# Causal attention stage: first loads, fills and bias row rearranged, output projection placed later in the program

### What is the reference?

```python
x = x + _L0_attn_ref(_layernorm(x), ...)
x = x + _L0_ffn_ref(_layernorm(x), ...)
# x: (1, 2048, 128), 16 heads of 64
xn = _layernorm(x)
q, k, v = xn @ wq.T + bq, xn @ wk.T + bk, xn @ wv.T + bv      # per head
q, k = _rope(q, k)                                            # q * cos + rotate(q) * sin
scores = jnp.einsum('bhqd,bhkd->bhqk', q, k)
scores = jnp.where(causal, -jnp.inf, scores)
attn = softmax(scores / 8.0)
out = jnp.einsum('bhqk,bhkd->bhqd', attn, v)
x = x + (out.reshape(1, 2048, 1024) @ wo.T + bo)
x = x + _L1_ffn_ref(_layernorm(x), ...)
```

### Which lines change?

The block that added the bias row on VectorE is gone; GpSimd adds the row inside the attention stage, after its fills, and the first O waits for it. The key-side fills become two per pair parity (all ones, in place of zeros with one row of ones), and come after the query-side fills. TensorE, ScalarE and VectorE no longer wait at the top for all fills and loads; each wait stands at its first user. The rotary table is loaded in four parts, each with its semaphore, and the masks go through `outputs[:, 1]`. In the list, O is entered four units after its D was placed; it was entered two units after D was due.

```diff
-                        later += [(g + 4, ("D", step_of[h])), (g + 6, ("O", step_of[h]))]
+                        later.append((g + 4, ("D", step_of[h])))
...
-                    put(later.popleft()[1])
+                    piece = later.popleft()[1]
+                    put(piece)
+                    if piece[0] == "D":
+                        later.append((g + 4, ("O", piece[1])))
...
         load_w(0)
-        sp.dma_start(rotary[:, :, :], rotary_in).then_inc(loaded, 16)
-        sp.dma_start(part[:, 0:2 * P], masks_in).then_inc(loaded, 16)
+        load_rotary(0)
+        sp.dma_start(outputs[:, 1, 0:2 * P], masks_in).then_inc(loaded_masks, 16)
+        for b in range(1, BLOCKS):
+            load_rotary(b)
         load_w(1)
         load_o(0)
         load_o(1)
-        sp.wait_ge(primed, 1)
+        sp.wait_ge(q_filled, 2)
...
+            if t == 0 and m == 0:                         # find_maxima
+                pe.wait_ge(cast, 2)
...
+            if t == 0:                                    # total
+                pe.wait_ge(primed, 1)
...
+                if t < SLOTS:                             # score, u == 0
+                    pe.wait_ge(q_filled, 2)
+                if j == 0 and p < 2:
+                    pe.wait_ge(k_filled, 2 * p + 2)
...
-        pe.wait_ge(primed, 1)
-        pe.wait_ge(cast, 2)
-        pe.wait_ge(loaded, 32)
...
-        act.wait_ge(primed, 1)
...
-        pool.memset(k_both[DH:P, :, 0, 1, :].bitcast(F32), 0.0).then_inc(zeroed, 1)
-        pool.memset(k_both[0:DH, :, 1, 1, :].bitcast(F32), 0.0).then_inc(zeroed, 1)
-        pool.memset(k_both[DH:DH + 1, :, 0, 1, :].bitcast(F32), 1.0).then_inc(zeroed, 1)
-        pool.memset(k_both[0:1, :, 1, 1, :].bitcast(F32), 1.0).then_inc(zeroed, 1)
-        pool.memset(q_low[DH:P, :, 0, :].bitcast(F32), 0.0).then_inc(zeroed, 1)
-        pool.memset(q_low[0:DH, :, 1, :].bitcast(F32), 0.0).then_inc(zeroed, 1)
+        pool.memset(q_low[DH:P, :, 0, :].bitcast(F32), 0.0).then_inc(q_filled, 1)
+        pool.memset(q_low[0:DH, :, 1, :].bitcast(F32), 0.0).then_inc(q_filled, 1)
+        for p in range(2):
+            pool.memset(k_both[DH:P, p, 0, 1, :].bitcast(F32), 1.0).then_inc(k_filled, 1)
+            pool.memset(k_both[0:DH, p, 1, 1, :].bitcast(F32), 1.0).then_inc(k_filled, 1)
         pool.memset(zeros[:, :], 0.0)
         pool.memset(ones[:, :], 1.0).then_inc(primed, 1)
+        pool.tensor_tensor(x[:, :, :], x[:, :, :], out_row.unsqueeze(1).broadcast_to([P, TILES, E]),
+                           ALU.add).then_inc(row_added, 1)
...
+            dve.wait_ge(loaded_r[t % BLOCKS], 16)         # times_cosine
...
+            if t == 0:                                    # add_out
+                dve.wait_ge(row_added, 1)
...
-        dve.wait_ge(loaded, 32)
-        dve.wait_ge(cast, 2)
...
-        add_row(1)
```

More of the change, by code:

```diff
@@ L1039, in _, with causal_attention @@
                 turn_hidden(i - 1)
-def causal_attention(nc, ctx, x, xnT, pairs_in, pairs_out, rotary_in, masks_in, minus_identity, identity):
+def causal_attention(nc, ctx, x, xnT, pairs_in, pairs_out, rotary_in, masks_in, minus_identity, identity, out_row):
     def sb(name, shape, dt=F32):
@@ L1090, in causal_attention @@
     side = ps("side", [P, SIDES, QB])
-    loaded = sem("loaded")
+    loaded_masks = sem("loaded_masks")
+    loaded_r = [sem(f"loaded_r{b}") for b in range(BLOCKS)]
+    row_added = sem("row_added")
     loaded_w = [sem("loaded_w0"), sem("loaded_w1")]
     loaded_o = [sem("loaded_o0"), sem("loaded_o1")]
-    zeroed = sem("zeroed")
+    k_filled = sem("k_filled")
+    q_filled = sem("q_filled")
     primed = sem("primed")
@@ L1218, in arranged @@
                     put(searches.popleft()[0])
-        for _, piece in later:
+        while later:
+            piece = later.popleft()[1]
             put(piece)
+            if piece[0] == "D":
+                later.append((TOTAL, ("O", piece[1])))
         assert not rotations and not searches
@@ L1302, in move_maxima, with load_rotary @@
                              aux[4 * h:4 * h + 4, :].bitcast(F32)).then_inc(aux_moved[t % 2], 16)
+        def load_rotary(b):
+            cols = slice(b * QB, (b + 1) * QB)
+            sp.dma_start(rotary[:, :, cols], rotary_in[:, :, cols]).then_inc(loaded_r[b], 16)
         load_w(0)
-        sp.dma_start(rotary[:, :, :], rotary_in).then_inc(loaded, 16)
-        sp.dma_start(part[:, 0:2 * P], masks_in).then_inc(loaded, 16)
+        load_rotary(0)
+        sp.dma_start(outputs[:, 1, 0:2 * P], masks_in).then_inc(loaded_masks, 16)
+        for b in range(1, BLOCKS):
+            load_rotary(b)
         load_w(1)
@@ L1535, in _ @@
         act.preload_act_table_set(LOG_EXP_SET)
-        act.wait_ge(loaded, 32)
-        act.activation(masks[:, :], part[:, 0:2 * P], ACT.Copy).then_inc(cast, 1)
         act.activation(identity_b[:, :], identity[:, :], ACT.Copy).then_inc(cast, 1)
-        act.wait_ge(primed, 1)
+        act.wait_ge(loaded_masks, 16)
+        act.activation(masks[:, :], outputs[:, 1, 0:2 * P], ACT.Copy).then_inc(cast, 1)
         open_pieces, scored = deque(), 0
@@ L1558, in _ @@
     def _(pool):
-        pool.memset(k_both[DH:P, :, 0, 1, :].bitcast(F32), 0.0).then_inc(zeroed, 1)
-        pool.wait_ge(zeroed, 1)
-        pool.memset(k_both[0:DH, :, 1, 1, :].bitcast(F32), 0.0).then_inc(zeroed, 1)
-        pool.wait_ge(zeroed, 2)
-        pool.memset(k_both[DH:DH + 1, :, 0, 1, :].bitcast(F32), 1.0).then_inc(zeroed, 1)
-        pool.wait_ge(zeroed, 3)
-        pool.memset(k_both[0:1, :, 1, 1, :].bitcast(F32), 1.0).then_inc(zeroed, 1)
-        pool.wait_ge(zeroed, 4)
-        pool.memset(q_low[DH:P, :, 0, :].bitcast(F32), 0.0).then_inc(zeroed, 1)
-        pool.wait_ge(zeroed, 5)
-        pool.memset(q_low[0:DH, :, 1, :].bitcast(F32), 0.0).then_inc(zeroed, 1)
-        pool.wait_ge(zeroed, 6)
+        pool.memset(q_low[DH:P, :, 0, :].bitcast(F32), 0.0).then_inc(q_filled, 1)
+        pool.memset(q_low[0:DH, :, 1, :].bitcast(F32), 0.0).then_inc(q_filled, 1)
+        pool.wait_ge(q_filled, 2)
+        for p in range(2):
+            if p:
+                pool.wait_ge(k_filled, 2)
+            pool.memset(k_both[DH:P, p, 0, 1, :].bitcast(F32), 1.0).then_inc(k_filled, 1)
+            pool.memset(k_both[0:DH, p, 1, 1, :].bitcast(F32), 1.0).then_inc(k_filled, 1)
+        pool.wait_ge(k_filled, 4)
         pool.memset(zeros[:, :], 0.0)
@@ L1573, in _ @@
         pool.wait_ge(primed, 1)
+        pool.tensor_tensor(x[:, :, :], x[:, :, :], out_row.unsqueeze(1).broadcast_to([P, TILES, E]),
+                           ALU.add).then_inc(row_added, 1)
+        pool.wait_ge(row_added, 1)
         for g in range(TOTAL):
@@ L1820, in run @@
             layer_norm(nc, stage, x, xnT, identity, "ln2")
-        add_row(1)
         with ExitStack() as stage:
-            causal_attention(nc, stage, x, xnT, causal_in, causal_out, rotary_in, masks_in, minus_identity, identity)
+            causal_attention(nc, stage, x, xnT, causal_in, causal_out, rotary_in, masks_in, minus_identity, identity,
+                             bias_rows[:, 1, :])
         with ExitStack() as stage:
```

### What does the profiler show before the change?

How to read it: one execution, slowest core, us unless ns; L and a number is a source line. 1 busy time by engine, 2 the same in 40 slices (tenths; PEclk the granted TensorE clock), 3 DMA queues, 4 the chain that set the end, 5 groups by cost and what they waited for, 6 DMA issues and landing times. The chain is left out here.

```text
span 2924.1 us, 28967 instructions
## 1 busy us (share of the span) xinstructions
PE 2528.5 (86%) x10104; PEld 1203.2 (41%) x10104; DVE 1815.5 (62%) x2560; ACT 1896.3 (65%) x1277; POOL 1778.8 (61%) x806
## 2 busy tenths in 40 slices
PE   3789999998999998998986547899999998989997
PEld 2434343433434343433332333444444444545443
DVE  6767676767767677766653754656555555546542
ACT  0699999999999999999998221233333333333333
POOL 0277777777777777777777232254546555545654
PEclk7899999999999999999998667899999999999998
DMA  4222121231221212212100012313122212212200
GB/s 137 53 48 67 35 78 36 46 81 35 64 51 39 77 35 49 71 40 67 23 12 1 8 54 55 70 33 72 41 53 50 55 39 55 50 43 46 54 12 19
DMA packets 86369, 143.01 MB, mean 49 GB/s; under 512 B 15170, under 2 KB 20802, under 8 KB 86098
## 3 DMA queue, kind: packets, MB, share of 16 engines
q1 hardware_dynamic: 86226, 141.17, 20.0%
HBM read 37.68 MB, written 27.28 MB: 22 GB/s over the span
## 5 line engine op out<-in xcount | busy, mean ns | idle before, releaser
L498 POOL TENSOR_TENSOR da_sums<-da_sums,da_weights 128x1024 f32<-128x1024 f32 x448 | 1069.3, 2387 | 171.4 <-ACT da_weights L473 134.4
L578 DVE TENSOR_SCALAR da_weights<-da_scores 128x1024 f32<-128x1024 f32 x512 | 624.6, 1220 | 371.9 <-PE da_scores L419 369.2
L1485 ACT ACTIVATE ca_weights<-ca_scores 128x512 f32<-128x512 f32 (+3 forms) x640 | 309.8, 532 | 672.6 <-PE ca_scores L1440 399.5
L1590 POOL TENSOR_TENSOR ca_sums<-ca_sums,ca_weights 128x1024 f32<-128x1024 f32 (+3 forms) x264 | 520.0, 1970 | 331.2 <-ACT ca_weights L1485 326.5
L434 PE MATMUL da_mixed<-da_weights,da_values 128*64 128x512 f32 x2048 | 593.9, 663 | 144.3 <-ACT da_weights L473 144.3
L418 PE MATMUL da_scores<-da_q_high,da_k_both 128*128 128x512 f32 x1024 | 517.7, 506 | 9.3 <-DMA da_q_low<-da_aux 5.7
L463 ACT ACTIVATE da_weights<-da_weights 128x4096 f32<-128x4096 f32 x128 | 456.4, 3614 | 102.2 <-DVE da_weights L578 101.9
L1640 DVE TENSOR_REDUCE ca_maxima<-ca_found 128x1 f32<-128x512 f32 (+3 forms) x640 | 368.3, 606 | 187.8 <-PE ca_found L1369 122.0
L471 ACT ACTIVATE da_weights<-da_weights,da_eps 128x4096 f32<-128x4096 f32 (+1 forms) x96 | 464.8, 4842 | 0.4
L473 ACT ACTIVATE da_weights<-da_weights 128x4096 f32<-128x4096 f32 (+1 forms) x96 | 457.0, 4760 | 9.1 <-ACT da_weights L471 0.4
L419 PE MATMUL da_scores<-da_q_low,da_k_both 128*128 128x512 f32 x1024 | 418.1, 408 | 0.0
(11 more groups left out here) (166 smaller groups left out, 2496.9 us busy)
## 6 DMA issues: line engine op xcount, KB each, us to landing
k_store<-da_top SPq DMA_DIRECT2D x128, 128.0 KB
da_k_both<-k_store SPq DMA_DIRECT2D x32, 512.0 KB
da_q_high<-da_top SPq DMA_DIRECT2D x128, 128.0 KB
ca_k_both<-ca_top SPq DMA_DIRECT2D x128, 128.0 KB, 2.3
ca_q_high<-ca_top SPq DMA_DIRECT2D x128, 128.0 KB, 2.3
k_store<-da_rest SPq DMA_DIRECT2D x64, 128.0 KB
da_q_low<-da_rest SPq DMA_DIRECT2D x64, 128.0 KB
ca_k_both<-ca_rest SPq DMA_DIRECT2D x64, 128.0 KB, 2.4
```

The costliest lines, as they stand in the source:

```text
L498: pool.tensor_tensor(total, total, weights[:, u % RING, :], ALU.add).then_inc(summed, 1)
L578: dve.tensor_scalar(weights[:, g % RING, :], scores[:, g % 2, :], -2.0, 0.0, ALU.mult, ALU.max).then_inc(clipped, 1)
L1485: act.activation(weights[:, g % RING, h, c0:QB], scores[:, k % BANKS, c0:QB], ACT.Exp, scale=SCALE).then_inc(weighed, 1)
L1590: pool.tensor_tensor(total, total, new, ALU.add).then_inc(summed, 1)
```

### What were the times without the change?

| | us |
|---|---|
| median of 3 runs (lowest to highest) | 2928.76 (2926.71 to 2939.1) |
| profiled execution, its own time | 2925.83 |
| its span in the trace | 2924.1 |
| TensorE matmul busy over the span | 2528.5 |
| first projection of the causal stage begins at | 1743.46 |
| last output projection of the stage begins at | 2894.69 |

### Faster or slower?

The kernel now needs 1.6% less time.

| | before | after |
|---|---|---|
| median (lowest to highest), us | 2928.65 (2926.71 to 2939.1) | 2884.07 (2880.64 to 2886.83) |
| ratio of the times, 95% interval | | 0.9843 (0.9821 to 0.9865) |
| profiled execution, us | 2925.83 | 2886.83 |
| its span, us | 2924.1 | 2884.7 |

The time fell by 44.6 us by the medians, 39.4 us between the two spans: the profiled execution of before was 2.8 us shorter than the median, and that of after was the longest of its four.

A forecast was written before the change was run, and what follows sets the result against it. The prediction took the unoverlapped head and, in the long middle, TensorE (183.65 of 200 us busy) as what bounds the stage. 2928.8 - 15.5 (head) - 24 (middle) = 2889 us, with 2872 to 2910 to hold 8 times in 10.

The forecast's parts named there:

- The head: Start of the attention stage, which nothing overlaps: 16.5 us from an earlier first projection, 1 us given back, so -15.5 us.
- a start at 1722.7: Head: the stage opens at about 1722.7, where VectorE's 2.29 us bias row addition had begun and loads started at 1725.25.
- a first projection 4 us later: Head: 4 us estimated to the first projection, at 1727 in place of 1743.46, with 0.92 MB of weights and rotary table.
- 1 us given back: Head: the rest of the rotary table shares the queues with the first key moves, priced at 1 us back.
- The middle: Long middle of the stage: four units between D and O cover TensorE's 40.8 us of waits ahead of O; -24 us.
- 60% of 40.8 us: Middle: part of TensorE's waits ahead of the output projection taken as gained, 24 us, since some gaps come back.
- The share that was to come back through D's bank: Middle: D holds one of three banks; projections already wait 13.1 us for it, and more will stand right behind D.
- the ways to the other side: Bank waits move onto projections, early gaps lower the clock: 20 us cost, 24 not gained, 2933 us; slower by over 0.5%: 0.02.

### Why the prediction came out as it did

The prediction was 2889 us, in a range of 2872 to 2910; the measured time is 2884.07 us. It lies in the range, with 44.6 us gained where 39.5 were forecast.

**The main cause.** 21.9 us of the 39.4 between the two traces come from the middle of the stage (from the first score to the last addition to x), and with only the list changed the time fell by 29.6 us, with only the loads, fills and bias row changed by 11.0: TensorE, the limiting engine, no longer stands ahead of the output projection (O) waiting for the inversion of the sums (D). Those waits fell from 40.8 to 2.0 us. The cause of the waits was where ScalarE had that inversion in its own order. In a step of before, D's matmuls were done at 2204.1, and ScalarE, idle from then to 2205.35 and again for 2.26 us, took the logarithm only at 2209.82, behind the weights of two more units and a small copy; the product reached TensorE at 2211.78, after it had idled 1.51 us. The run that shows it moved nothing on TensorE: with ScalarE's inversion taken right after the next weighing, in the kernel before, the time fell from 2926.64 to 2891.56 us and TensorE's idle time in the middle from 103.4 to 73.6 us. The Trainium skill, TensorE: Matmul & The Clock Gate, "Architectural detail: the array is 16× 32×32, not 1× 128×128", says that ScalarE and VectorE take their instructions strictly in order; the trace agrees, with D's result ready and ScalarE idle twice before the inversion.

**The head.** Forecast: 15.5 us, from a start at 1722.7, a first projection 4 us later, and 1 us given back where the key moves meet the rest of the table's load. Measured, counted from the norm ahead of the stage: 16.2 us to the first score; the first projection came 3.2 us after the first load's issue, and 1.2 us came back by the first search. Each of these held within about 1 us. From the first projection to the first search passed 15.3 us before and 16.5 after. With TensorE's wait for all fills put back, so that the key moves start later, behind the loads, it was 15.2 again: the 1.2 us is there only where the key moves follow closely on the loads, as forecast. In that run the first score came 6.9 us later than in the changed kernel, so the shorter fills and the moved bias row have 9.4 us of the head.

**The middle.** The distance from D to the output projection went from two units to four. Forecast: 60% of 40.8 us, or 24; the traces show 21.9. The wait went as forecast. The share that was to come back through D's bank was placed on the projections, and that step failed: their waits for it stayed (13.1 us before, 13.2 after), while the spreading of the maxima and the projection of values got 5.8 us of such waits. In all, TensorE's idle time fell by 26.8 us. So of the 38.8 us that went ahead of the output projection, 12.0 came back as other idle time (5.9 for D's bank, 6.1 elsewhere) and 4.9 as busy time. The 60% was a guess and not worked out, and it named the bank alone; that these three terms together came so near to it was luck.

**What the sum left out: the granted clock.** The sum took busy time as fixed; a lower clock stood only among the ways to the other side, from more gaps early in the stage. The same 4,638 matmuls of the middle took 1024.3 us before, 1029.2 after, 1036.3 with the output projection three units behind D, and 1018.6 with the early inversion. That is a spread of 17.7 us, with one trace each. Added up over stretches of 1 us, the lower level of the clock was granted for 72.9, 92.0, 107.8 and 57.9 us of the middle, and the matmul busy time in it was 55.5, 68.1, 82.3 and 42.6 us. With half of that taken off, since the same matmuls take nearly twice as long there (1.98 against 1.08 us for the four below), the four have 996.6, 995.1, 995.2 and 997.3 us, in the order before, after, three units, early inversion: the clock accounts for the spread.

In the changed kernel the clock took back 5 us of the middle here; busy time is 7.1 of the 9.0 us by which the middle was longer with three units than with four, though both had lost the wait (idle time 78.5 and 76.6 us), and it is 3.4 and 4.5 of the 5 us by which the middle is longer with the earlier head (1127.7 to 1132.8, and 1100.4 to 1105.8 with the new list). The loss did not come early in the stage: the lower level lasted 45.2 us before and 47.1 after in the first 100 us of the middle. Here is the place where most of it happens in the changed kernel, first in stretches of 10 us (length, busy of each engine, granted clock), then in TensorE's timeline:

```profile
2400.00:2410.00 10.00, 9.49 (x36) 4.33 (x34) 6.32 (x10) 3.03 (x6) 5.98 (x3) 1.00 0.00 0
2410.00:2420.00 10.00, 5.83 (x17) 2.88 (x18) 2.39 (x5) 2.98 (x6) 3.78 (x2) 0.62 0.00 0
2420.00:2430.00 10.00, 10.00 (x39) 5.15 (x40) 4.19 (x7) 1.25 (x3) 2.29 (x2) 0.70 0.37 81
```

```profile
2412.20 0.41 PE L1397 MATMUL ca_side<-minus_identity,ca_highest 128*8 128x128 f32 x2 [2.71 <-DVE ca_outputs L1672]
...
2413.07 1.98 PE L1478 MATMUL ca_mixed<-ca_weights,ca_values 128*64 128x512 f32 x4
```

TensorE idled 2.71 us for D's bank, and the four mixing matmuls behind it took 1.98 us; the mean granted clock of the stretch was 0.62, and 0.70 in the next one, where 0.5 stands for 1.2 GHz and 1.0 for 2.4 GHz. Three stretches of 1 us show the fall and the return:

```profile
2411.00:2412.00 1.00, 0.00 (x0) 0.00 (x0) 0.64 (x1) 0.33 (x1) 1.00 (x1) 1.00 0.00 0
...
2413.00:2414.00 1.00, 1.00 (x6) 0.30 (x4) 0.29 (x1) 0.00 (x0) 0.00 (x0) 0.50 0.00 0
...
2426.00:2427.00 1.00, 1.00 (x8) 0.71 (x6) 0.49 (x1) 0.00 (x0) 0.00 (x0) 0.96 0.00 0
```

The lower level lasted 13.7 us here, of the 19.1 by which it lasted longer after than before. At the same place of the kernel before, with a gap of 2.62 us, the clock stayed at full speed (stretches of 10 us again) and four such matmuls took 1.08 us:

```profile
2428.00:2438.00 10.00, 7.38 (x32) 3.66 (x32) 4.16 (x8) 3.24 (x6) 6.41 (x3) 1.00 0.00 0
2438.00:2448.00 10.00, 7.83 (x41) 4.25 (x38) 5.01 (x10) 2.80 (x6) 2.35 (x1) 1.00 0.36 81
```

The Trainium skill, TensorE: Matmul & The Clock Gate, "What's actually happening", says that "the default state is throttled, and activity releases the throttle"; the rows agree as far as the fall comes behind a gap (0.62 in the stretch that holds the 2.71 us). Which of two nearly equal gaps brings it is not settled by these runs. Nor is it known how much of the spread is the placement of pieces and how much would differ from one execution of a kernel to the next, and no run changed the clock by itself.

**Left over.** By the medians the gain was 44.6 us, by the traces 39.4. Executions of one kernel differ by more than the 5 us between these (14 of the kernel before took 2923.55 to 2934.61 us, at mean clocks between 0.921 and 0.929), so a term of 3 us can't be told from one pair of traces.

### What carries over to other kernels?

When the limiting engine waits for a result with two hops behind it, look at where each helper engine has its hop in its own order: here moving the consumer later took away 27.6 us of the limiting engine's idle time, moving the helper's instruction earlier 29.8 us, and the second needs no change on the limiting engine. The two together were not run. In a head that nothing overlaps each wait should stand at its first user; here that and the shorter fills brought the first score 15.0 us forward and the time 11.0 us down when nothing else was changed. Judge a reordering by idle time and busy time apart, since busy time differed by up to 18 us with the granted clock while the instructions stayed the same.

### What did the runs show of the hardware?

- The busy time of the same 4,638 matmuls in four arrangements was 1018.6 to 1036.3 us, at mean granted clocks of 0.97 to 0.95; the lower level was granted for 57.9 to 107.8 us. Two gaps of 2.6 and 2.7 us at the same place of the program had different results: a full clock behind the one, the lower level for 13.7 us behind the other.
- GpSimd's fills went by the elements in a partition and not by the partitions: 3.50 us for 1 x 4096 and 3.51 for 64 x 4096, and 1.80 for 64 x 2048. A fill of one row costs as much as one of 64.
- The bias row took 2.29 us on VectorE and 4.50 us on GpSimd. The Trainium skill, GPSIMD Engine Reference, "4.1 Engine selection", gives GpSimd as about twice as slow for additions of two inputs; the rows agree, with 1.97 times. Nothing waited for it here: it lay beside the loads and moves of the head, from 1733.02 to 1737.52, and the first score came at 1750.89.
